# Ends of two stages of a twelve-part transformer kernel: one attention batch joined to the gated stage, and the routed last stage split by batch

**Profile.** One profiled execution on the slowest core, in us unless ns is written; L12 is line 12 of the kernel. 1 busy time (PEld: TensorE's weight loads), 2 busy tenths in 40 slices (PEclk: granted clock), 3 DMA queues, 4 the chain that ended last, 5 costly groups with the idle time before them and its releaser, 6 DMA issues.

```text
span 669.8 us, 11410 instructions
## 1 busy us (share of the span) xinstructions
PE 569.5 (85%) x4075; PEld 459.9 (69%) x4075; DVE 442.6 (66%) x954; ACT 252.0 (38%) x738; POOL 308.2 (46%) x385
## 2 busy tenths in 40 slices
PE   1899978895899899987899999999998888986282
PEld 0787767674897566555789889888886676765281
DVE  4999999967684622223867677677454588884625
ACT  3323333233234233321153254344326467675020
POOL 0245566565351377682675666676563111121101
PEclk9999999899899899998999999999999999998677
DMA  7200100360014136212000006000000000000001
GB/s 261 64 16 17 17 16 17 123 257 1 11 33 177 36 104 219 59 41 80 15 17 17 17 1 220 1 0 2 1 1 9 9 9 18 10 1 2 0 1 63
DMA packets 14951, 32.92 MB, mean 49 GB/s; under 512 B 2512, under 2 KB 11504, under 8 KB 14000
## 3 DMA queue, kind: packets, MB, share of 16 engines
q1 hardware_dynamic: 12544, 25.64, 11.5%
q0 software_dynamic: 2208, 6.03, 2.9%
q10 hardware_dynamic: 144, 0.52, 0.3%
HBM read 27.05 MB, written 5.14 MB: 48 GB/s over the span
## 4 chain that ended last, share of the span: by engine, by line
PE 40%; issue 30%; POOL 10%; DVE 8%; POOLq 6%; ACT 3%; DVEq 2%; DMA 1%; SPq 0%; ACTq 0%
PE PS L1952 7%; PE PS L1910 6%; PE PS L1678 5%; PE PS L1820 4%; PE PS L1926 3%; POOL WK L291 3%; PE PS L1637 2%; POOL X L526 2%; PE PS L1841 2%; POOLq L566 1%; PE PS L1936 1%; POOL shift L548 1%; ACT WK L1491 1%; POOL back_dram L621 1%; PE PS L1839 1%
## 5 line engine op out<-in xcount | busy, mean ns | idle before, releaser
L1309 ACT ACTIVATE WK<-PS 128x256 f32<-128x256 f32 (+4 forms) x160 | 65.3, 447 | 78.4 <-PE PS L1936 16.3
L1910 PE MATMUL PS<-XT,big 128*128 128x128 f32 x512 | 64.7, 281 | 4.5 <-DVE WK L1136 4.0
L1910 PEld LDWEIGHTS PS<-XT,big 128*128 128x128 f32 x512 | 60.5, 194 | 11.5 <-DVE WK L1163 6.2
L1491 ACT ACTIVATE WK<-PS,nmx 128x64 f32<-128x64 f32 (+1 forms) x128 | 41.5, 353 | 64.4 <-DVE nmx L1171 64.4
L1637 PE MATMUL PS<-WK,const 128*128 128x256 f32 x256 | 57.7, 384 | 3.1 <-DVE WK L822 3.1
L1637 PEld LDWEIGHTS PS<-WK,const 128*128 128x128 f32 x256 | 49.2, 193 | 11.7 <-issue 4.7
L1952 PE MATMUL PS<-big,WK 128*128 128x256 f32 x256 | 56.7, 380 | 0.7 <-ACT WK L1309 0.7
L1952 PEld LDWEIGHTS PS<-big,WK 128*128 128x128 f32 x256 | 48.1, 190 | 7.6 <-ACT WK L1309 1.5
L522 POOL TENSOR_TENSOR ve<-mv,const 128x1 f32<-128x1 f32 x16 | 3.2, 200 | 103.9 <-DVE mv L720 103.9
L291 POOL TENSOR_TENSOR WK<-down 128x320 f32<-128x320 f32 x32 | 22.0, 719 | 61.3 <-DVE WK L789 61.3
L668 POOL TENSOR_TENSOR WK<-WK 128x512 f32<-128x512 f32 x32 | 40.7, 1271 | 20.2 <-DVE WK L1163 20.2
(11 more groups left out here) (300 smaller groups left out, 1344.9 us busy)
## 6 DMA issues: line engine op xcount, KB each, us to landing
gu_w<-in_gu_w SPq DMA_DIRECT2D x1, 3528.0 KB, 11.3
WK<-taps_dram SPq DMA_DIRECT2D x16, 128.0 KB, 3.0
WK<-in_expert_down_w SPq DMA_DIRECT2D x1, 2048.0 KB, 7.5
big<-in_wq SPq DMA_DIRECT2D x1, 2048.0 KB, 7.7
big<-in_wo SPq DMA_DIRECT2D x1, 2048.0 KB, 8.7
signs<-back_dram SPq DMA_DIRECT2D x8, 256.0 KB, 2.8
down<-in_ctxE SPq DMA_DIRECT2D x1, 1536.0 KB, 12.3
x_dram<-X SPq DMA_DIRECT2D x8, 128.0 KB, 1.7
```

Of the source, the lines that this page charges most:

```text
L1309: return act.activation(dst, src, ACT.Copy)
L1491: last = act.activation(weights(i)[:, n * w:(n + 1) * w], PS[:, k, n * w:(n + 1) * w], ACT.Exp, bias=nmx[:, b % 2, h:h + 1], scale=D1 ** - ...
L1910: last = pe.matmul(item_ps(2 + i)[:, n * T:(n + 1) * T], wq[:, k, c:c + D1], XT[:, b % 2, k, :], start=(k == 0), stop=(k == KC - 1))
```

**Timings so far.**

| what | us |
|---|---|
| time, median of 3 runs (lowest to highest) | 674.9 (674.27 to 675.61) |
| time of the profiled execution | 671.64 |
| span of the profiled execution | 669.8 |
| busy TensorE, VectorE, ScalarE, GpSimd | 569.5, 442.6, 252.0, 308.2 |

**Reference program.**

```python
x = ln(x + bitlinear attention(x))        # 1: 16 heads of 16, softmax over the heads of one token
x = ln(x + gated convolution(ctx, ctx, x))# 2: y convolved along tokens; out = sum_i(y_ij * q_i)
x = ln(x + routed experts(x))             # 3: top 2 of 8 experts, and a shared one
x = ln(x + causal attention(x))           # 4: 16 heads of 128, one key head
x = ln(x + cross attention(x, ctx))       # 5: 32 heads of 8, rms-normalised q and k
# 6: per batch, the 16 tokens with the largest logits go through a feed-forward block
logits = x @ Wr + br
weights, idx = top_k(logits, 16)
h = gelu(x[tokens] @ W1 + b1)
x = ln(x.at[tokens].add(softmax(weights) * (h @ W2 + b2)))   # and x itself is added once more by the residual
```

**Modification.** In the first attention, the last two batches form the value sums of heads 0 to 7 on TensorE and those of heads 8 to 15 by a VectorE reduction. The last batch's quantisation, projection, residual and normalisation move into the gated stage, with row buffers and a PSUM bank of their own. In the gated stage, VectorE adds two of the sixteen products for batches 2 to 7, and TensorE sums one fewer matmul for each half. In the causal attention, one normalisation of a routed batch moves from ahead of the reciprocals to ahead of the last rotation. In the cross attention, transposes come in the order queries 0, keys 0, queries 1, keys 1, and scores wait for the halves that they read. In the last stage, logits of batches 0 to 3 come during the cross attention, and go through DRAM to every partition; batches 4 to 6 and 7 are ranked and picked apart, gathers write only the 16 columns of a batch, and the final normalisation and the stores are split.

```diff
+EARLY = 4
+ENDS = ((0, 6), (6, 8))
+PAIRED = range(2, B)
+BANKS = (0, 2, 1, 3)
...
+SPLIT = B - 2
...
+        def row_set(j, p, s):
+
+            return 2 + p if s == 0 and j == PAIRS - 1 else p
+
+        def gated_normed(b):
+
+            return 2 + B + b + (b >= 2)
...
+            sp.wait_ge(S["F_logit"], EARLY)
+            sp.dma_start(logit_dram.ap(), F["logit"][:, 0:EARLY]).then_inc(S["F_put"], 16)
+            sp.wait_ge(S["F_put"], 16)
+            sp.dma_start(WK[3][:, 0, 1280:1280 + EARLY * P], bass.AP(logit_dram, 0, [[0, P], [1, EARLY * P]])).then_inc(S["F_got"], 16)
+            stores = ((0, 3), (3, 6), (6, 7), (7, 8))
+            for lo, hi in stores:
+                sp.wait_ge(S["F_out"], hi)
+                sp.dma_start(a["out"][lo:hi, :, :].rearrange("b t c -> t b c"), X[:, lo:hi, :]).then_inc(S["F_stored"], 16)
+            sp.wait_ge(S["F_stored"], 16 * len(stores))
...
-            pool.wait_ge(S["F_stats"], B)
-            pool.tensor_scalar(F["ve"], F["mv"][:, :, 1], LN_EPS, None, ALU.add)
-            pool.drain()
-            pool.tensor_tensor(F["rstd"], F["ve"], cst("minus_half", B), ALU.pow).then_inc(S["F_rstd"], 1)
+            for lo, hi in ENDS:
+                pool.wait_ge(S["F_stats"], hi)
+                pool.tensor_scalar(F["ve"][:, lo:hi], F["mv"][:, lo:hi, 1], LN_EPS, None, ALU.add)
+                pool.drain()
+                pool.tensor_tensor(F["rstd"][:, lo:hi], F["ve"][:, lo:hi], cst("minus_half", hi - lo), ALU.pow).then_inc(S["F_rstd"], 1)
...
+                if b >= SPLIT:
+                    n = H0 // 2
+                    dve.tensor_tensor(pv_terms[:, 0:2048].rearrange("p (g h d) -> p g h d", g=H0, h=n),
+                                      e[:, :, 0:n].unsqueeze(3).broadcast_to([P, H0, n, D0]),
+                                      v.unsqueeze(2).broadcast_to([P, H0, n, D0]), ALU.mult).then_inc(S["A_pv"], 2)
+                    dve.tensor_tensor(pv_terms[:, 2048:4096].rearrange("p (h d g) -> p h d g", h=n, d=D0),
+                                      probs(b % 2)[:, C // 2:C].rearrange("p (h g) -> p h g", h=n)
+                                      .unsqueeze(2).broadcast_to([P, n, D0, H0]),
+                                      v.rearrange("p g d -> p d g").unsqueeze(1).broadcast_to([P, n, D0, H0]), ALU.mult)
+                    dve.drain()
+                    dve.tensor_reduce(att_of(b)[:, C // 2:C], pv_terms[:, 2048:4096].rearrange("p (n g) -> p n g", g=H0),
+                                      AX.X, ALU.add)
+                for half in range(2 if b < SPLIT else 0):
...
+                if b in PAIRED:
+                    dve.drain()
+                    last = dve.tensor_tensor(gated(p)[:, :, 0, :], gated(p)[:, :, 0, :], gated(p)[:, :, 1, :], ALU.add)
...
-            def residual(j, p):
-                dve.wait_ge(S["B_o"], nth(j, p))
-                r_free(j, p, 1)
-                dve.tensor_tensor(R[:, p, :], bank(p, 1)[:, 0:C], X[:, j * 2 + p, :], ALU.add)
+            def gated_residual(b):
+                j, p = divmod(b, 2)
+                dve.wait_ge(S["B_o"], b + 1)
+                dve.wait_ge(normed, 2 + B - 3 + b if b < 2 else gated_normed(b - 2))
+                dve.tensor_tensor(R[:, p, :], bank(p, 1)[:, 0:C], X[:, b, :], ALU.add)
                 ln_stats(j, p, 1)
 
             for b in range(B):
-                residual(b // 2, b % 2)
+                gated_residual(b)
                 if b + 2 < B:
                     gate((b + 2) // 2, b % 2)
+                if b == 1:
+                    residual(B - 1)
...
                         row_max(b, i)
-                    if b + 2 < B:
-                        normalise_experts(b + 2)
                     one_over_sum(b, 0)
                     one_over_sum(b, 1)
                 if b + 1 < B:
@@ -1196,6 +1241,8 @@
                     one_over_sum(b, 2)
                 if b + 1 < B:
                     for i in range(4):
+                        if 2 <= b + 2 < B and i == 3:
+                            normalise_experts(b + 2)
                         rope_q(b + 1, i)
...
-                for i in range(2, 4):
-                    dve.wait_ge(S["E_qkT"], nth(j, p, 4, i + 1))
-                    last = dve.tensor_copy(ET(p, i), bank(p, i).bitcast(BF16))
-                last.then_inc(S["E_kT_sb"], 1)
+                for i in range(2):
+                    dve.wait_ge(S["E_kT"], nth(j, p, 2, i + 1))
+                    dve.tensor_copy(ET(p, 2 + i), bank(p, 2 + i).bitcast(BF16)).then_inc(S["E_kT_sb"], 1)
+
+            def logit(b):
+                dve.wait_ge(normed, 2 + 4 * B + b + 1)
+                dve.tensor_tensor_reduce(F["junk"], X[:, b, :], wr, 1.0, 0.0, ALU.mult, ALU.add, F["raw"][:, b:b + 1])
+                dve.drain()
+                dve.tensor_scalar(F["logit"][:, b:b + 1], F["raw"][:, b:b + 1], br, None, ALU.add).then_inc(S["F_logit"], 1)
...
             def turn(new, old):
                 if new and new != (0, 0):
                     normalise_qk(*new)
+                if new is None:
+                    for b in range(EARLY, B - 1):
+                        logit(b)
+                    diagonals(range(EARLY, B - 1))
+                    dve.wait_ge(S["F_got"], 16)
+                    ranks(0, EARLY, F["row"])
+                    picks(0, EARLY)
                 if old:
                     residual(*old)
                 if new:
                     copy_kT(*new)
+                    b = 2 * new[0] + new[1] - 2
+                    if b == 0:
+                        dve.wait_ge(w5_in, 96)
+                    if 0 <= b < EARLY:
+                        logit(b)
 
...
+            ranks(EARLY, B - 1, PS[:, 0, 0:(B - 1 - EARLY) * P].rearrange("p (b t) -> p b t", t=P))
+            picks(EARLY, B - 1)
+            logit(B - 1)
+            diagonals((B - 1,))
+            dve.tensor_scalar(F["R"], X[:, :, :], 2.0, None, ALU.mult)
+            dve.wait_ge(S["F_row"], 2)
+            ranks(B - 1, B, PS[:, 1, 0:P].unsqueeze(1))
+            picks(B - 1, B)
+            dve.wait_ge(S["F_gath"], 1)
+            dve.tensor_copy(F["gath"], PS[:, 2:2 + KC, 0:P]).then_inc(S["F_gath_sb"], 1)
...
+            for lo, hi in ENDS:
+                for b in range(lo, hi):
+                    dve.wait_ge(S["F_back"], b + 1)
+                    dve.scalar_tensor_tensor(F["R"][:, b, :], PS[:, b, 0:C], F["w"][:, b:b + 1],
+                                             F["R"][:, b, :], ALU.mult, ALU.add)
+                dve.drain()
+                for b in range(lo, hi):
+                    dve.bn_stats(F["st"][:, b, :], F["R"][:, b, :])
+                dve.drain()
+                for b in range(lo, hi):
+                    dve.bn_aggr(F["mv"][:, b, :], F["st"][:, b, :]).then_inc(S["F_stats"], 1)
+            for n, (lo, hi) in enumerate(ENDS):
+                dve.wait_ge(S["F_rstd"], n + 1)
+                for b in range(lo, hi):
+                    dve.tensor_scalar(X[:, b, :], F["R"][:, b, :], F["mv"][:, b, 0:1], F["rstd"][:, b:b + 1],
+                                      ALU.subtract, ALU.mult).then_inc(S["F_out"], 1)
...
+                if b == 0:
+                    normalise(PAIRS - 1, 0, 0, B - 1)
+                    quantise_att(B - 1)
+                    copy_attT(B - 1)
                 if b >= 2:
                     copy_xT_all(b - 2)
-                normalise(b // 2, b % 2, 1)
+                normalise(b // 2, b % 2, 1, B + b + (b >= 2))
+                if b == 1:
+                    normalise(PAIRS - 1, 1, 0, B + 2)
...
+                if b >= SPLIT:
+                    pe.wait_ge(S["A_pv"], 2 * b + 2)
+                    for g in range(H0):
+                        last = pe.matmul(att_ps[:, 0:P], ident, pv_terms[:, g * P:(g + 1) * P], start=(g == 0), stop=(g == H0 - 1))
+                for half in range(2 if b < SPLIT else 0):
...
                 for l in range(2):
-                    for i in range(DS):
+                    for i in (0, *range(2, DS)) if j * 2 + p in PAIRED else range(DS):
...
             for b in range(B):
                 if b == 1:
-                    pe.wait_ge(stats, B)
+                    pe.wait_ge(stats, B - 1)
                 gated_sums(b // 2, b % 2)
+                if b + 2 == B - 1:
+                    pe.wait_ge(normed, 2 + B + 2)
                 if b + 2 < B:
                     turn_x((b + 2) // 2, b % 2, 1, "B")
+                if b == 1:
+                    transpose_att(B - 1)
+                    project(B - 1)
                 if b >= 2:
...
-                for i in range(4):
+                for i in (0, 2, 1, 3):
                     for n in range(8):
                         c = (8 * i + n) * P
                         last = pe.transpose(bank(p, i).bitcast(BF16)[:, n * P:(n + 1) * P], WK[0][:, p, :].bitcast(BF16)[:, c:c + P],
                                             ident_bf[:, :])
-                    last.then_inc(S["E_qkT"], 1)
```

(112 more changed lines are left out.)

137 lines of the change are left out of this document (55 added, 82 removed).

**Estimate beforehand.** TensorE was taken to bound most of the kernel, but to idle at both main places while one batch drains through VectorE, GpSimd and ScalarE. Terms -8, -1 and -14.5 us gave -23.5: 651.5 us, in 645 to 660.

**Effect.** Run time went down by 3.4%.

The changed kernel takes 651.95 us (median of four runs, 651.0 to 652.88) against 674.86 us before: a ratio of 0.966, 95% interval [0.964, 0.968], 22.9 us faster. Its profiled execution has a span of 649.5 us. The profiled execution of before, at 671.64 us, was 3.2 us quicker than its own median, so the two spans differ by only 20.3 us; where single traces are compared, two or three microseconds are spread of executions.

What follows compares the result with a forecast made beforehand.

Steps and rivals of the forecast that it cites:

- Last stage: From the last logit to the end: earlier ranks, narrow gather -15 us, slow clock +2.5, halved final writes -2; about -14.5 us.
- +2.5: Last stage: the up product, now starting earlier, begins on a slow clock (200 ns a matmul against 119), costing 2.5 us.
- +2.5 - 2 = +0.5: Last stage, from the up product on: slow clock costs 2.5 us, halved final writes save 2 us.
- The fear that the moved ranks delay the last cross residual: Cross to last stage: part of the strongest opposing case, giving 678 us; slower overall had chance 0.02.
- The gated sums no longer wait for the last projection: Start of the gated stage: gated sums start without waiting for the last batch's projection, another 5 us earlier.
- the 8 predicted: Attention and gated part: halved value sums, no wait for the last projection and paired products, together about -8 us.
- Halved value sums on TensorE: End of first attention: half the heads off TensorE for two batches, 2.4 us earlier for one, 1 us the other.
- Paired products: Gated stage: dropping 2 of 16 products for six batches saves TensorE 2.7 us, VectorE adds; counted 1 us.
- The moved causal operation: Causal attention: moving one normalisation on VectorE was predicted to change nothing.
- Cross stage: Cross attention: scores start after half the copies, exponentials 0.7 us earlier per batch, VectorE gets four logits; -1 us.

**Why the time fell, and where the prediction held.**

The main cause is the last stage. With its part of the change alone, the kernel took 661.24 us against 675.16: 13.9 of the 22.9 us. Ranks and picks of seven of the eight batches were moved into time in which VectorE waited for the cross attention and its last normalisation, and behind the last logit stands the work of one batch: 4.3 us from it to the gather, against 14.9 us for eight. Of the gather, 4 instructions (1.03 us) stand behind the last pick instead of 32 (6.38 us). That each writes 16 columns instead of 128 gives little: in the trace the 32 instructions together still take 5.84 us. With the whole change, the stretch from the last cross scores to the feed-forward's first product (the up product) fell from 33.2 to 18.4 us.

The prediction was 651.5 us, in 645 to 660, and the time is 651.95. That it is so close is luck: the gated part gained about 3 us less than predicted, and an operation that was put at nothing gained 2 to 3 us. Step by step:

- Last stage, -14.5 us predicted: held, at -13.9. The up product does start on a slow clock, as foretold: 5.53 us against 3.82, and 6.59 with this part alone, where +2.5 had been counted. From its start to the end it is 24.5 us against 24.0, and +2.5 - 2 = +0.5 had been counted; but in that trace both terms are 0.8 us smaller, +1.7 for the up product and -1.2 for all behind it. The fear that the moved ranks delay the last cross residual came true in part: it starts 6.6 us behind the last cross scores instead of 5.1.
- The gated sums no longer wait for the last projection, 5 us predicted: held; they start 5.5 us earlier in the traces, and 6.1 us earlier with the value sums whole, so this is the join's. What failed is the rest of the sum for this part: the gated stage then grew from 34.1 to 38.9 us. TensorE is idle in it for 3.3 us, and two batches on a slow clock lose 4.4 us against full pace where 1.3 was lost before; the pairing gives part of that back. The attention and gated part alone gained 5.2 us (669.99 us against 675.16), not the 8 predicted.
- Halved value sums on TensorE, 3.4 us predicted: this term failed. With the value sums whole again the kernel took 652.3 us, no different from 651.95. VectorE's share of them grew from 4.48 to 8.24 us a batch, since the reduction of 2.29 us had been counted but the second product took 3.68 us instead of about 2.2. TensorE saved 3.3 us in one batch and only 1.2 in the last one, and its granted clock up to the gated sums was 0.80, against 1.00 with the value sums whole.
- Paired products, 1 us predicted: this term failed as well. Without the pairing the kernel took 650.28 us. The addition stands between VectorE's products and TensorE's sums: without it TensorE waited 1.40 us instead of 2.19 ahead of batch 4, and then ran that batch at full pace.
- What the prediction left out in the gated stage is a wait by order. ScalarE's program had the joined batch's normalisation ahead of the copies of q for batch 4; it stood idle for 3.44 us, and TensorE lost 2.19 us behind it. With that normalisation behind the copies the gap was 0.62 us. The Trainium skill, "PSUM — Partial Sum Buffer", section "Engine vs sequencer instructions", calls the queue of ScalarE strict FIFO; the trace agrees, as the copies started at 181.87 us, 0.5 us after the normalisation that they do not depend on, though their inputs were there at 178.3. The time gained by the other order was 1.1 us (650.88 us), inside the interval.
- Slow matmuls in the gated stage were not foreseen. Batch 4 took 6.20 us at a granted clock near 0.53 where its neighbours took 3.37. In eight traces it was slow in the four in which TensorE waited 2.18 or 2.19 us ahead of it (4.90 to 6.20 us), and at full pace in the four with a wait of 1.40 us, 0.62 us or none. The Trainium skill, "TensorE: Matmul & The Clock Gate", section "HAM oscillation — how this bites in real kernels", describes TensorE falling back to its lower clock after waits between bursts of work; the traces agree for batch 4. Batch 0, with a wait of 2.06 to 3.05 us shortly ahead of it, was slow in all eight traces, the one of before included (5.01 to 6.57 us against 3.74), and also where TensorE was busy for 19.56 of the 26.10 us ahead of it at a granted clock of 1.00; what sets its length stays open.
- The moved causal operation, nothing predicted: wrong, and the second large error. Put back alone, the kernel took 655.27 us, so it is worth 3.3 us by medians, 1.9 us by the length of the stage. It stood on VectorE between the last row maximum and the key rotation, and TensorE waited for that rotation: 0.57 us with it there and 0.19 without, five times in the stage, which is the 1.9 us. The prediction never looked at the wait there. The page of the profile before shows it, 4.0 us ahead of TensorE's queries (L1910), released by VectorE's L1136:

```profile
L1910 PE MATMUL PS<-XT,big 128*128 128x128 f32 x512 | 64.7, 281 | 4.5 <-DVE WK L1136 4.0
```

- Cross stage, -1 us predicted: of the right sign, and at most that large. From first to last scores it takes 82.1 us against 82.4 (81.5 to 82.1 in the five traces with the finer waits); the kernel with the early logits but the old waits had 82.8. So the finer waits gave some 0.7 us and the logits took back 0.4. These are differences between single traces, and this term was not run by itself.

The parts come near the whole: 13.9 for the last stage (the logits' 0.4 is in it), 5.2 for the attention and gated part, 3.3 for the causal operation and 0.7 for the finer waits make 23.1 us, beside 22.9 measured; with 1.9 for the causal operation it is 21.7. Each of the medians is uncertain by a microsecond or more, so this shows that no large part is missing, and no more.

**What to carry to other kernels.**

A serial tail that handles all batches at once is worth splitting by batch: what hangs on the last one is short, and most of the rest fits into waits that exist already (here it overran one by 1.5 us). When work of one stage is put into the next, read each engine's program for what now stands ahead of the operation that the bottleneck waits for; here a normalisation not yet needed, ahead of copies that were, left TensorE a wait of 2.19 us and slow matmuls behind it, and a 0.41 us operation ahead of a key rotation cost more than splitting the value sums between two engines gave. Taking work off TensorE in front of a gap gave nothing, because the other engine's added work was as long.

**What the runs showed of the hardware.**

One batch of the gated sums turned slow with the wait ahead of it. In the four traces in which TensorE waited 2.18 or 2.19 us ahead of batch 4, its 28 instructions took 4.90 to 6.20 us; in the one with a wait of 0.62 us they took 3.39, and 32 instructions took 3.82 to 3.84 us in those with a wait of 1.40 us or none. The first batch of the stage was slow in all eight traces, 5.01 to 6.57 us for 32 instructions against 3.74 at full pace. It took 5.28, 5.91 and 6.46 us in three kernels whose attention and gated parts are the same, so a gain of about a microsecond read there from one trace means nothing. Against full pace the two batches together lost 4.4 us in the kernel after, 2.8 with the normalisation moved, and 1.3 in the kernel before.

Two VectorE products of the same size, 128x2048 elements, took 2.28 and 3.68 us (2.28 and 3.64 in the next batch). A GpSimd operation on 128x1 elements ran beside each of them and was as long as the product beside it, 2.20 and 3.66 us, where such an operation took 0.19 us alone. It does not explain the slower product: with the value sums whole on TensorE, two GpSimd operations of 2.19 and 2.25 us ran beside the same stage's two products, and these took 4.48 us together. What is left is the order of their operands' and output's elements, in which they differ; that was not tried by itself.
